# Two key groups ahead of the transposes, and split products in the second small attention

### What is the reference?

```python
# first small attention: keys and values come from the context
qry = attend_from @ w_q + b_q                # attend_from = layernorm(x)
kv = attend_to @ w_kv + b_kv                 # attend_to = context
logits = einsum('bshd,bzhd->bhsz', qry, key) - triu(ones) * 1e12
x = x + einsum('bhsz,bzhd->bshd', softmax(logits), val) @ w_out + b_out
# second small attention: all three come from the normalized tokens
x1 = layernorm(x)
Q = heads(x1 @ Wq.T + bq); K = heads(x1 @ Wk.T + bk); V = heads(x1 @ Wv.T + bv)
probs = softmax(Q K^T / sqrt(dk))
combined = probs + 0.5 * (intervened - probs)   # intervened: key 0 zeroed, renormalized
x = x + (combined @ V) @ Wo.T + bo
```

### What does the change do?

In the first small attention the first two key groups (m = 0, 1) are multiplied ahead of the transposes of the normalized tokens; they get PSUM banks 0 and 1, and ScalarE reads them ahead of the transposes' copies. In the second small attention the query, key and value products are each done as three products of fp32r operands: with hi the operand rounded and lo = operand - hi, hi*hi + hi*lo + lo*hi. ScalarE rounds the three weights (128x2048 each) and VectorE subtracts, one weight per block of the first small attention's softmax loop; the token matrix is rounded by ScalarE from PSUM and its remainder subtracted by VectorE from PSUM. The rounded weights take the place where the first expert weights of the last layer were loaded, so these loads now wait for the second small attention's last value tile.

```diff
--- before.py
+++ after.py
@@ -246,6 +246,10 @@
 
         wqA, wkA, wvA, woA, ctx_head = (part(at, KD, D) for at in (17, 21, 48, 52, 64))
         wqB, wkB, wvB, woB = (part(4 * n, KD, D) for n in range(4))
+        wB_hi = [overlay(f"wB_hi{n}", at * 2 * KB, [P, KD, D], F32R) for n, at in enumerate((17, 21, 48))]
+        wB_lo = [overlay(f"wB_lo{n}", at * 2 * KB, [P, KD, D], F32R) for n, at in enumerate((0, 4, 8))]
+        xT_hi = overlay("xT_hi", 136 * KB, [P, KD, T], F32R)
+        xT_lo = overlay("xT_lo", 37 * 2 * KB, [P, KD, T], F32R)
         qT = part(25, G, T)
         kT = part(29, G, T)
         vt = part(33, B, D)
...
@@ -380,7 +387,7 @@
 
 
         def turn_plan(st):
-            return [((st, "turn", b), "act") for b in range(B)]
+            return [((st, "turn", b), "dve" if st == "n4" else "act") for b in range(B)]
 
         plan1 = turn_plan("n0") + [(("q0", m), "dve") for m in range(G)]
         tiles1 = Tiles(s1, plan1)
@@ -406,8 +413,10 @@
             return st == "4"
 
         def small_plan(st):
-            p = turn_plan("n" + st) + [(("q" + st, m), "dve", m) for m in range(G)]
-            p += [(("k" + st, m), "act") for m in range(G)] + [(("v" + st, 0), "dve")]
+            early = 2 if st == "3" else 0
+            p = [(("k" + st, m), "act", m) for m in range(early)]
+            p += turn_plan("n" + st) + [(("q" + st, m), "dve", m) for m in range(G)]
+            p += [(("k" + st, m), "act") for m in range(early, G)] + [(("v" + st, 0), "dve")]
             p += [(("s" + st, 0, r), "exp", r) for r in range(4)]
             p += [(("v" + st, b), "dve") for b in range(1, B)]
             if st == "3":
@@ -591,13 +600,12 @@
             for dst, src in ((wqB, "wqB"), (wkB, "wkB"), (wvB, "wvB"), (woB, "woB")):
                 sp.dma_start(dst, a[src]).then_inc(wE_loaded, 16)
 
-            sp.wait_ge(tiles3.ready, tiles3.number[("o3", B - 1)] + 1)
-
             def small_loads(n, e):
                 for dst, src in ((wg[n], "wg"), (wu[n], "wu"), (wd[n], "wd")):
                     sp.dma_start(dst, a[src][bass.ds(e, 1)].rearrange("o p k f -> (o p) k f"))\
                       .then_inc(wF_loaded[n], 16)
 
+            tiles3.wait_ready(sp, ("v4", B - 1))
             for n in range(2):
                 small_loads(n, n)
             tiles3.wait_ready(sp, ("o4", B - 1))
@@ -919,12 +927,25 @@
 
 
             def small_attention(st, norm, kbias, wait_w):
-                std(norm)
-                turn_read(tiles3, "n" + st, xnT)
-                for m in range(G):
+                def k_read_small(m):
                     tiles3.wait_ready(act, ("k" + st, m))
                     act.activation(kT[:, m], ps[:, tiles3.bank(("k" + st, m))], ACT.Identity,
                                    bias=col(kbias, m)).then_inc(tiles3.read["act"], 1)
+
+                early = 2 if st == "3" else 0
+                std(norm)
+                for m in range(early):
+                    k_read_small(m)
+                if st == "3":
+                    turn_read(tiles3, "n3", xnT)
+                else:
+                    for b in range(B):
+                        tiles3.wait_ready(act, ("n4", "turn", b))
+                        act.activation(xT_hi[:, :, b * P:(b + 1) * P],
+                                       ps[:, tiles3.bank(("n4", "turn", b))].rearrange("p (k t) -> p k t", k=KD),
+                                       ACT.Copy).then_inc(xT_rounded, 1)
+                for m in range(early, G):
+                    k_read_small(m)
                 base = 0 if st == "3" else B * G
 
                 def exps(b, r):
@@ -978,7 +999,14 @@
                         turned_read(b, 2)
                         for r in following[1:]:
                             exps(b + 1, r)
+                        if b < 3:
+                            round_weight(b)
                 values_read(B - 1)
+
+            def round_weight(n):
+                act.wait_ge(wE_loaded, 4 * 16)
+                tiles3.wait_ready(act, (("q3", G - 1), ("k3", G - 1), "row0")[n])
+                act.activation(wB_hi[n][:], (wqB, wkB, wvB)[n], ACT.Copy).then_inc(wB_rounded, 1)
 
             row0v = small[:, 4:8]
             small_attention("3", 3, "bk1", 9)
@@ -1430,6 +1458,12 @@
 
             def small_attention(st, norm, qbias, vbias, obias):
                 layernorm(norm, with_stats=False)
+                if st == "4":
+                    for b in range(B):
+                        t, bank = slice(b * P, (b + 1) * P), tiles3.bank(("n4", "turn", b))
+                        dve.wait_ge(xT_rounded, b + 1)
+                        dve.tensor_tensor(xT_lo[:, :, t], ps[:, bank].rearrange("p (k t) -> p k t", k=KD),
+                                          xT_hi[:, :, t].bitcast(F32), ALU.subtract).then_inc(tiles3.read["dve"], 1)
                 for m in range(G):
                     tiles3.wait_ready(dve, ("q" + st, m))
                     dve.tensor_scalar(qT[:, m], ps[:, tiles3.bank(("q" + st, m))], col(qbias, m),
@@ -1502,6 +1536,10 @@
                     else:
                         for r in following[:1]:
                             score_max(b + 1, r)
+                        if b >= 1:
+                            dve.wait_ge(wB_rounded, b)
+                            dve.tensor_tensor(wB_lo[b - 1][:], (wqB, wkB, wvB)[b - 1], wB_hi[b - 1][:].bitcast(F32),
+                                              ALU.subtract).then_inc(wB_split, 1)
                         turned_read(b, 1)
                         for r in following[1:2]:
                             score_max(b + 1, r)
@@ -1608,6 +1646,23 @@
                 pe.matmul(out, a_hi, b_hi, start=first, stop=False)
                 pe.matmul(out, a_hi, b_lo, start=False, stop=False)
                 return pe.matmul(out, a_lo, b_hi, start=False, stop=last)
+
+            def channels_split(key, n, m):
+
+                tiles3.wait_free(pe, key)
+                for k in range(KD):
+                    ins = three(ps[:, tiles3.bank(key)], wB_hi[n][:, k, m * P:(m + 1) * P], wB_lo[n][:, k, m * P:(m + 1) * P],
+                                xT_hi[:, k], xT_lo[:, k], k == 0, k == KD - 1)
+                ins.then_inc(tiles3.ready, 1)
+
+            def tokens_split(key, n, b):
+
+                t = slice(b * P, (b + 1) * P)
+                tiles3.wait_free(pe, key)
+                for k in range(KD):
+                    ins = three(ps[:, tiles3.bank(key)], xT_hi[:, k, t], xT_lo[:, k, t], wB_hi[n][:, k], wB_lo[n][:, k],
+                                k == 0, k == KD - 1)
+                ins.then_inc(tiles3.ready, 1)
 
             def project_k(tile, n, j):
                 g, at = n % G, slot_of(n // G, j)
@@ -1882,14 +1937,30 @@
 
 
             def small_attention(st, norm, wq, wk, wv, wo, kvT):
+                early = 2 if st == "3" else 0
+                if early:
+                    pe.wait_ge(wD_loaded, 4 * 16)
+                for m in range(early):
+                    by_channel(tiles3, ("k" + st, m), wk, m, kvT)
                 turn(tiles3, "n" + st, xn, lambda b: pe.wait_ge(xn_ready[norm], b + 1))
                 tiles3.wait_read(pe, ("n" + st, "turn", B - 1))
                 pe.wait_ge(*((wD_loaded, 5 * 16) if st == "3" else (wE_loaded, 4 * 16)))
+                if st == "4":
+                    pe.wait_ge(wB_split, 3)
                 for m in range(G):
-                    by_channel(tiles3, ("q" + st, m), wq, m, xnT)
-                for m in range(G):
-                    by_channel(tiles3, ("k" + st, m), wk, m, kvT)
-                by_token(tiles3, ("v" + st, 0), kvT, 0, wv, 0, D)
+                    if st == "3":
+                        by_channel(tiles3, ("q3", m), wq, m, xnT)
+                    else:
+                        channels_split(("q4", m), 0, m)
+                for m in range(early, G):
+                    if st == "3":
+                        by_channel(tiles3, ("k3", m), wk, m, kvT)
+                    else:
+                        channels_split(("k4", m), 1, m)
+                if st == "3":
+                    by_token(tiles3, ("v3", 0), kvT, 0, wv, 0, D)
+                else:
+                    tokens_split(("v4", 0), 2, 0)
                 tiles3.wait_read(pe, ("q" + st, G - 1))
                 tiles3.wait_read(pe, ("k" + st, G - 1))
 
@@ -1941,7 +2012,10 @@
                     pe.wait_ge(mask_rounded, 2)
                 scores(0)
                 for b in range(1, B):
-                    by_token(tiles3, ("v" + st, b), kvT, b, wv, 0, D)
+                    if st == "3":
+                        by_token(tiles3, ("v3", b), kvT, b, wv, 0, D)
+                    else:
+                        tokens_split(("v4", b), 2, b)
                 if st == "3":
 
                     pe.wait_ge(csum_ready, 1)
```

More of the change, by code:

```diff
@@ L364, in build @@
         wE_loaded = sem("wE_loaded")
+        wB_rounded = sem("wB_rounded")
+        wB_split = sem("wB_split")
+        xT_rounded = sem("xT_rounded")
```

### What does the profiler show before the change?

How to read it: one execution, slowest core, us unless ns; L and a number is a source line. 1 busy time by engine, 2 the same in 40 slices (tenths; PEclk the granted TensorE clock), 3 DMA queues, 4 the chain that set the end, 5 groups by cost and what they waited for, 6 DMA issues and landing times.

```text
span 1520.0 us, 25535 instructions
## 1 busy us (share of the span) xinstructions
PE 1412.9 (93%) x10344; PEld 1093.3 (72%) x10344; DVE 767.9 (51%) x1203; ACT 588.0 (39%) x1091; POOL 216.0 (14%) x368
## 2 busy tenths in 40 slices
PE   7999999999999999997998869999999799787697
PEld 4888888888778888754558459999999646444585
DVE  6245654555445644454848235555555625336423
ACT  4244544455344444443343114444454315134110
POOL 4312321223012311100011010000000103113101
PEclk9999999999999999999997969999999899999699
DMA  6161301131112111151000535999999500200573
GB/s 237 29 222 38 129 24 29 29 117 49 24 29 83 51 29 29 27 222 65 1 0 1 222 139 215 343 351 342 349 343 351 226 0 1 83 1 1 216 265 107
DMA packets 46365, 190.86 MB, mean 126 GB/s; under 512 B 7992, under 2 KB 8120, under 8 KB 30912
## 3 DMA queue, kind: packets, MB, share of 16 engines
q1 hardware_dynamic: 44992, 185.34, 33.9%
q0 software_dynamic: 1280, 4.20, 0.9%
HBM read 158.31 MB, written 14.42 MB: 114 GB/s over the span
## 4 chain that ended last, share of the span: by engine, by line
PE 83%; DVE 7%; DMA 4%; POOL 2%; ACT 2%; issue 1%; SPq 1%; DVEq 0%; ACTq 0%; POOLq 0%
PE ps L1608 11%; PE ps L1850 10%; PE ps L1610 10%; PE ps L1609 10%; PE ps L1582 9%; PE ps L1651 7%; PE ps L1574 6%; PE ps L1642 5%; PE ps L1662 4%; POOL arena L745 2%; PE ps L1987 1%; DMA tokens_at<-arena 1%; PE ps L1566 1%; DVE sums L1467 1%; PE ps L1798 1%
## 5 line engine op out<-in xcount | busy, mean ns | idle before, releaser
L1099 DVE TENSOR_REDUCE negmax<-ps 128x1 f32<-128x1024 f32 x128 | 151.1, 1220 | 90.3 <-PE ps L1642 90.2
L1850 PEld LDWEIGHTS ps<-arena,w1q 128*128 128x128 f32 x1408 | 163.8, 193 | 3.3 <-issue 0.8
L1850 PE MATMUL ps<-arena,w1q 128*128 128x128 f32 x1408 | 164.2, 277 | 0.0
L1651 PEld LDWEIGHTS ps<-ident,probs 128*128 128x128 f32 x1024 | 115.2, 141 | 58.9 <-issue 50.7
L1608 PE MATMUL ps<-w_hi,ctx_hi 128*128 128x256 f32 x512 | 150.2, 293 | 0.8 <-ACT K_tile L791 0.8
L1609 PE MATMUL ps<-w_lo,ctx_hi 128*128 128x256 f32 x512 | 144.7, 283 | 0.0
L1610 PE MATMUL ps<-w_hi,ctx_lo 128*128 128x256 f32 x512 | 144.4, 282 | 0.0
L803 ACT ACTIVATE probs<-ps,negmax 128x1024 f32<-128x1024 f32 x128 | 141.7, 1121 | 1.8 <-PE ps L1651 1.8
L1651 PE MATMUL ps<-ident,probs 128*128 128x128 f32 x1024 | 138.3, 278 | 2.1 <-DVE probsT L1107 1.2
L1404 DVE TENSOR_TENSOR w_lo<-arena,w_hi 128x2048 fp32r<-128x2048 f32 x44 | 100.8, 2290 | 60.3 <-ACT w_hi L911 60.3
L1107 DVE COPY probsT<-ps 128x512 f32<-128x512 f32 x128 | 87.8, 686 | 84.6 <-PE ps L1651 84.6
(11 more groups left out here) (256 smaller groups left out, 2383.9 us busy)
## 6 DMA issues: line engine op xcount, KB each, us to landing
w1q<-in_w SPq DMA_DIRECT2D x44, 1026.0 KB, 6.9
arena<-in_w SPq DMA_DIRECT2D x44, 1024.0 KB, 9.1
ctx_raw<-in_ctxT SPq DMA_DIRECT2D x16, 1024.0 KB, 5.1
K_rows<-K_tile SPq DMA_DIRECT2D x256, 64.0 KB, 2.0
tokens_at<-zeros SPq DMA_DIRECT2D x24, 256.0 KB, 3.1
arena<-in_wg SPq DMA_DIRECT2D x11, 512.0 KB, 4.0
arena<-in_wu SPq DMA_DIRECT2D x11, 512.0 KB, 5.2
arena<-in_wd SPq DMA_DIRECT2D x11, 512.0 KB, 7.5
```

The lines of the kernel that those rows point to most:

```text
L1099: ins = dve.tensor_reduce(negmax[:, i % 2, 1 + c:2 + c], ps[:, 2 * c:2 * c + 2], AX.XY, ALU.max)
L1651: ins = pe.transpose(ps[:, 4 + q % 2, (c % 4) * P:(c % 4 + 1) * P], probs[:, c * P:(c + 1) * P], ident[:])
L1850: ins = pe.matmul(ps[:, q % 2, m * P:(m + 1) * P], w1q[q][:, k * FQ + m * P:k * FQ + (m + 1) * P], xg[:, k], start=(k == 0), stop=(k == KD ...
```

### What were the times without the change?

| | |
|---|---|
| median of three runs | 1525.26 us (1523.98 to 1527.06) |
| the profiled execution's own time | 1523.25 us |
| its span | 1520.0 us, mean granted clock 0.959 |
| TensorE busy | 1412.9 us, 93% of the span |
| VectorE busy | 767.9 us, 51% |
| ScalarE busy | 588.0 us, 39% |
| GpSimd busy | 216.0 us, 14% |
| first small attention (from its LayerNorm) | 1207.6 to 1308.2 us |
| second small attention | 1309.0 to 1406.5 us |

### Did it help?

Run time went down by 0.56%.

| | before | after |
|---|---|---|
| median | 1525.26 us (1519.94 to 1532.80, five runs) | 1513.85 us (1512.42 to 1518.22, five runs) |
| ratio | | 0.9944, 95% interval 0.9925 to 0.9962 |
| profiled execution, its span | 1523.25, 1520.0 us | 1513.5, 1511.4 us |
| granted clock, mean | 0.959 | 0.955 |

The kernel is faster, but by less than forecast: 1525.26 x (1 - 0.9944) = 8.5 us (5.8 to 11.4 by the interval) against 14.4. The two medians by themselves differ by 11.4 us, which is the interval's far end. The median lies in the stated range of 1506.5 to 1516.5 us; the ratio puts the time at 1516.7 us, just above it.

What follows compares the result with a forecast made beforehand. TensorE was taken to bound both attention stretches, with the chain of waits running through its products apart from LayerNorm and softmax waits. Terms -8 - 8.2 + 0.75 + 1.0 = -14.4 gave 1510.8 us, range 1506.5 to 1516.5.

Steps and rivals of the forecast that it cites:

- The early key groups: First attention, TensorE's 7.5 us wait for normalized tokens: 8 of 32 products fit there, 9.0 us saved, counted as 8.
- The price of the weight subtractions: First attention's softmax loop, VectorE's queue: three subtractions of 2.29 us mostly fit gaps; 0.5 charged for two rounds, 1.0 us.
- The split products: Second attention: 48 products of 0.867 us become 144 of 0.23, 41.6 against 33.4 us, 8.2 saved.
- the tokens' subtraction: Second attention: the token split adds a PSUM subtraction behind the last copy, estimated at 0.75 us.
- The strongest way to end slower: TensorE's clock falls before the early keys; second attention's products also run low: near 1550 us; any slower end had chance 0.02.
- The milder rival: First attention's softmax loop: each weight subtraction fully on the path, about 1517 us; no separate chance given.

### Why the gain was right in kind and too large in size

**The early key groups: right, undersized.** I took 8 us off: 8 of 32 products into TensorE's idle hole of 7.5 us, with part of the clock's gain. It was 10.6, from 54.33 to 43.73 us between the LayerNorm and GpSimd's first scaling, and the same in every kernel timed that has the keys early. The eight early products took 7.0 us and ended ahead of the normalized tokens. The 24 products left took 20.87 us against 29.85 for 32, 9.0 less; 1.5 more came from the transposes, from whose start to the first query product it took 4.33 us before and 2.81 after. That second gain was not in my sum. Before, TensorE idled and the granted clock was 0.50 from 1210 to 1215 us; with the keys in the hole it stayed at 1.00. The Trainium skill, page "TensorE: Matmul & The Clock Gate", section "What's actually happening", describes a clock that has two levels and is released by activity; the trace agrees, with 1.00 from 1210 to 1215 us where the hole was filled and 0.50 where it was not.

**The price of the weight subtractions: the step that failed.** I saw that three 2.29 us subtractions enter VectorE's queue in the first attention's softmax loop, looked for room in that queue (one window of 10 us, with VectorE busy for 7.61; its neighbour from 1270 to 1280 us had 9.27), and charged 1.0 us. The loop grew by 8.1 us, from 47.07 to 55.17. This is the main cause of the missing gain, and it is not queue time but the wait of GpSimd for a VectorE instruction that runs at the same moment, with a slower TensorE behind it. With a one-input sum of the same 2.28 us in the same place, in a kernel that leaves out the weights' remainder, the loop took 46.99 us and the kernel 1508.37 us, ratio 0.9889 to before against 0.9944. The parts of the 8.1 us:

- about 4.1 us: GpSimd's scaling, on the critical path, stands still while the subtraction runs. Its four instructions took 6.08 us instead of 4.04 in two blocks. With the subtraction moved behind them, to the end of each block, they took 4.04 again, each subtraction 2.28, and the loop 48.80 us.
- about 0.9 us: in another block GpSimd came first, VectorE's subtraction waited and took 3.18 us instead of 2.29, and the block grew from 9.79 to 10.66.
- about 3.1 us: TensorE's low clock in the same two blocks, where the output product took 4.51 and 4.64 instead of 3.45 us and four transposes 1.11 instead of 0.66. With filler transposes in TensorE's waits and GpSimd's holds as they were, the output product took 3.45 and 3.44, and the loop lost 3.1 us. In the third block the slow work follows an idle wait of 2.39 us behind the hold. In the last block four transposes were slow already ahead of the hold's wait (1.12 us), and with the keys alone moved and no subtraction at all the output product there took 4.13 us; so for the last block's 1.65 us it is not shown that the hold brought them about.

I had read busy shares and asked whether the instruction fits its own engine's gaps. I had not asked what runs on GpSimd meanwhile. The Trainium skill, page "SBUF — State Buffer", section "Who interferes with whom", says that a VectorE instruction with two SBUF inputs contends with a GpSimd instruction that reads SBUF, that the order of issue decides which of two blocks, and that `tensor_reduce` on trn2 never contends. The traces agree in all three: 6.08 against 4.04 us, one instruction held at a time in either order, and 4.04 beside the 2.28 us sum. The sum differs from the subtraction in its output too, which is only 128x4, and no run changes the second input alone. But with the subtraction moved last, a VectorE copy of 128x512 out of PSUM, which writes to SBUF, took 0.69 us in the midst of GpSimd's four scalings, and these took 4.04; so writing alone did not hold GpSimd there.

**The split products: right in mechanism, oversized.** I took 8.2 us off for the products (33.4 for 144 of them, which is 0.232 us each; at the 0.23 of the rows it would be 33.1) and added 0.75 for the tokens' subtraction, net 7.45. The second attention became 4.7 us shorter. From LayerNorm to the first product it took 7.55 instead of 6.51 us, 1.0 more; the remainder's subtraction is 0.70 of it. From there to the first softmax sum it was 36.49 instead of 43.41, 6.9 less: later products ran at 0.23 us as assumed, but the first ones at 0.43, since the clock was at 0.50 just ahead of them, and before it was at 1.00 when the products began. The softmax part behind was 1.2 longer; there an output product took 5.96 us where it had taken 3.70, and the windows show 0.58 granted. This slow product came with the split products in all four kernels that have them (5.96, 5.85, 5.40 and 5.87 us), and in neither of the two with plain products (3.70 both before and with the keys alone moved). So it goes with the splitting; by which step is not shown. What it costs varies: with the subtraction moved last, the same softmax part took 48.1 us, against 48.4 before and 49.5 after the change.

**The strongest way to end slower** that I named was a clock that falls ahead of the early keys, for a time near 1550. It did not happen: 1.00 was granted from 1205 to 1220 us, and of the 144 split products only about the first eight were slow. The milder rival, each subtraction fully on the path, gave about 1517; the ratio's 1516.7 meets it by luck, as its three terms of 2.3 us are not what was measured: holds of 2.04, 2.04 and 0.9, and 3.1 of clock.

**The sum.** -10.6 + 8.1 - 4.7 = -7.2 us in the two attentions, against the forecast's -8 + 1.0 - 7.45, some -14.4. The rest of the span's 8.6 lies outside, where executions differ by more: the part behind took 111.1 to 114.0 us in six profiles. With the subtraction moved behind GpSimd's work, the same stretch gained 14.2 us. That it is so near the forecast is in part luck, as the terms differ (-10.6 + 1.7 - 5.3), and the device times of that kernel (1512.32 us, ratio 0.9883 to 0.9938) do not tell it from the changed kernel.

### What carries over to other kernels?

Before an instruction is put into an engine's idle time, look at what the other engines do at that moment: here a VectorE subtraction of two SBUF tensors stopped a GpSimd instruction that the critical path waited for, for 2 us in each of two blocks. Put it where GpSimd is idle: here that took the loop from 55.17 to 48.80 us. Price a wait ahead of TensorE with the clock that follows: in the third block 2.04 us of hold cost 3.6.

### What did the runs show of the hardware?

- VectorE's subtraction of two SBUF tensors and GpSimd's scaling hold each other: a scaling issued 0.23 us behind the subtraction took 3.08 us instead of 1.04 and ended 0.9 us after it, and the subtraction waited in turn when GpSimd was first (3.18 instead of 2.29 us). A sum over one SBUF tensor, as long as the subtraction, did neither (2.28 us beside 4.04).
- The places where TensorE's clock is low are not the same in two kernels that do the same work in another order: with the keys alone moved, 64 records of the second attention took 30.01 instead of 27.73 us and an output product 4.13 instead of 3.44. The loop and the second attention together gave back 2.8 of the 10.6 us in that profile. Whether the edit or the execution set these places is not shown.
